# Cross-attention: one exponential ahead of each turned-tile copy on ScalarE in place of two

## The chip, the cores and the metric

The kernel runs on all 8 cores of one Trainium2 chip. Each core computes 2 of the 16 samples by itself, and no core waits for another. The time is the device time in microseconds (us) of the slowest core.

## The reference

A decoder of two layers on `x` [16, 128, 512] with a context `ctx_2048` of the same shape. Each layer is three blocks with a residual sum and a layer norm behind each:

```
x = _layernorm(x + _L0_attn_ref(x, ...))
x = _layernorm(x + _L0_xattn_ref(x, ctx_2048, W_q, W_kv, W_out, b_out))     # the change is here
x = _layernorm(x + _L0_ffn_ref(x, ...))
x = _layernorm(x + _L1_attn_ref(x, ...))
x = _layernorm(x + _L1_xattn_ref(16, 128, 512, w, u, x, ctx_2048))
x = _layernorm(x + _L1_ffn_ref(x, w1, w2))
```

The block that the change touches is the cross-attention of the first layer: 8 heads of width 64, for each sample

```
q = xs @ W_q;  k, v = split(cs @ W_kv)
attn = softmax(einsum('bhqd,bhkd->bhqk', q * scale, k))
out = einsum('bhqk,bhkd->bhqd', attn, v) @ W_out + b_out
```

with 512 queries and 512 keys (the feature axis of `x` and of the context is the sequence here), all in f32.

## The kernel before

The program is a row of blocks, one for each part of the decoder; a barrier of all engines stands between two of them (line 507 is the end of the cross-attention's block). Inside a block every engine has its own instruction list, written out by loops in Python and run in that order; engines wait for each other by semaphores only.

**Units, steps, pairs.** The cross-attention works on 8 units (2 samples x 4 pairs of heads). A unit has 4 steps `t`, one for each 128 queries, so there are 32 steps, and a step has two halves `e` = 0 and 1, one for each head of the pair. The loop on every engine goes over `p`, from -2 to 19, and takes two steps at a time; "pair p" below is one turn of this loop. In pair p TensorE computes the scores of the steps 2p+2 and 2p+3 (ahead) and turns the steps 2p and 2p+1 (now), so the pairs -1 to 14 have scores and the pairs 0 to 15 have turns.

**What happens to a half step.** TensorE writes 128x512 scores into one of four PSUM banks, `xs00`, `xs01` (even steps, e = 0, 1), `xs10`, `xs11` (odd steps) (`scores`, L625). VectorE takes the row maximum (`maxima`, L733). ScalarE computes the exponential into the SBUF tile `px` with the row sums in `xsum` (`exps`, L683); this frees the `xs` bank. VectorE inverts the sum (`inverse`, L738). GpSimd multiplies (L817, `px`). TensorE transposes the four 128x128 blocks into a bank `xt0` for e = 0 or `xt1` for e = 1 (`turn`, L633). ScalarE copies `xt0` into `pT` (`turned`, L677) and VectorE copies `xt1` (`turned`, L743); this frees the bank for the next step, since there is one `xt` bank for each half. Two pairs later TensorE multiplies by the values (`weigh`, L648) into `xo`, ScalarE copies it to `oT` (`output`, L701), and a projection `y` follows (L611), added up by VectorE (L760, L763).

**Projections between.** A table `SLOTS` puts the projections of queries (`q`, L607), keys (`k`, L605), values (`v`, L609) and the output (`y`) into a pair at one of three places: EARLY (ahead of both turns), MIDDLE (between the two turns) and LATE (behind them). The pairs differ by this: 0 and 2 have a `q` MIDDLE and nothing EARLY; 1 and 11 have a `k` MIDDLE and nothing EARLY; 3, 5, 7, 9 have a `v` EARLY and a `k` LATE; 4, 6, 8, 10, 12 have a `y` EARLY and a `q` MIDDLE (12: `y` and `q` too); 13 and 15 have none; 14 has a `y` EARLY. ScalarE copies each `q` (L693) and the even `v` (pairs 3 and 7; L695) out of PSUM, VectorE each `k` (L753) and the odd `v` (pairs 5 and 9; L755).

**What sets the order.** ScalarE's list in a pair is: `output`, the exponentials, the EARLY copies, the first turned tile, exponentials, the MIDDLE copies, the second turned tile, the LATE copies. VectorE's is: three maxima, EARLY, the first turned tile, the fourth maximum, three reciprocals, MIDDLE, the second turned tile, the fourth reciprocal, LATE. TensorE's is: both scores, EARLY, turn, MIDDLE, turn, LATE, two `weigh` steps.

Of the kernel before, what the change touches and what calls it, by code (L numbers as in the profile page):

```python
# [499 lines left out]
def layer0_cross_attention(nc, dram, x1, x2, cross, cross_in, d1, d1_in, d2, d2_in, early, early_in, W, second_in, ident):  # L500
# [6 lines left out]
    with ExitStack() as ctx:  # L507
# [69 lines left out]
        def at(p, place):  # L577
            return SLOTS.get(p, ([], [], []))[place]
# [5 lines left out]
        @block.sync  # L584
        def _(sp):
            sp.dma_start(early["vectors"][:], dram["vectors"]).then_inc(early_in["vectors"], 16)
            sp.dma_start(early["square"][:], dram["agg"]).then_inc(early_in["agg"], 16)
            sp.dma_start(early["d1b"][:], dram["d1b"]).then_inc(early_in["d1b"], 16)
            sp.dma_start(d1[:], dram["d1"]).then_inc(d1_in, 16)
            sp.dma_start(W["gate"][:], dram["gate"]).then_inc(second_in, 16)  # L590
            sp.dma_start(W["columns1"][:], dram["columns1"]).then_inc(second_in, 16)
            sp.dma_start(W["rows1"][:], dram["rows1"].to_broadcast([128, 5 * D])).then_inc(second_in, 16)
            sp.dma_start(d2[:], dram["d2"]).then_inc(d2_in, 16)
# [78 lines left out]
        @block.scalar  # L672
        def _(act):
            def turned(t):
                u, i = divmod(t, 4)
                act.wait_ge(xt[0].filled, xt[0].full(0, f"t{t}"))
                act.activation(pT[:, u % 2, 0, :, i * 128:(i + 1) * 128], xt[0].t[:].rearrange("p (m q) -> p m q", m=4), ACT.Copy)\  # L677
                    .then_inc(xt[0].drained, 1)

            def exps(t, e):  # L680
                bank = xs[t % 2][e]
                act.wait_ge(x_max[e], t + 1)
                act.activation(px[:, t % 4, e, :], bank.t[:], ACT.Exp, bias=xmax[:, t % 4, e:e + 1],  # L683
                               accum_out=xsum[:, t % 4, e:e + 1]).then_inc(bank.drained, 1)

            def keep(use):
                kind, n = use[0], int(use[1:])
                bank = proj_bank[use]
                if use in BY_VECTOR or kind in BY_VECTOR:
                    return  # L690
                act.wait_ge(bank.filled, bank.full(0, use))
                if kind == "q":
                    act.activation(q[:, n % 2, :], bank.t[:], ACT.Copy, scale=float(DX) ** -0.5).then_inc(bank.drained, 1)  # L693
                else:
                    act.activation(v[:, n // 4, n % 4, :], bank.t[:], ACT.Copy).then_inc(bank.drained, 1)  # L695

            def output(u):
                act.wait_ge(xo.filled, xo.full(0, f"o{u}"))
                if u >= 2:
                    act.wait_ge(xo.filled, xo.full(0, f"y{u - 2}"))  # L700
                act.activation(oT[:, u % 2, :], xo.t[:], ACT.Copy).then_inc(xo.drained, 1)  # L701

            for p in range(FIRST, LAST):
                ahead = 0 <= p + 1 < DOUBLES
                now = 0 <= p < DOUBLES
                if p >= 4 and p % 2 == 0 and (p - 4) // 2 < UNITS:
                    output((p - 4) // 2)
                if ahead:
                    exps(2 * p + 2, 0)
                    exps(2 * p + 2, 1)  # L710
                for use in at(p, EARLY):
                    keep(use)
                if now:
                    turned(2 * p)
                if ahead:
                    exps(2 * p + 3, 0)
                    exps(2 * p + 3, 1)
                for use in at(p, MIDDLE):
                    keep(use)
                if now:  # L720
                    turned(2 * p + 1)
                for use in at(p, LATE):
                    keep(use)

# [1265 lines left out]
```

## Time and profile before

| what | value |
|---|---|
| time, median of 3 runs | 468.93 us (467.28, 468.93, 488.41) |
| time of the profiled execution | 470.1 us |
| its span, slowest core (core 3) | 468.1 us |
| spans of all 8 cores | 462.7 to 468.1 us |
| mean granted TensorE clock of the cores | 0.909 to 0.913 |
| the cross-attention in the span | about 120 to 254.7 us |

The profile is of one execution. Its time is 2.0 us above the span of its slowest core, and 1.2 us above the median of the runs. The engines are PE (TensorE, with PEld for its weight loads), DVE (VectorE), ACT (ScalarE), POOL (GpSimd) and SP (the queue that issues DMAs). A row of the timeline gives the start, the time from the first start to the last end, the engine, the line, the operation with its tiles and the count; in brackets the time for which the engine had stood idle just before, and what ended that.

### The profile page before, as it was taken

The numbers are of one execution on the slowest core, as the hardware profiler recorded it, in microseconds if no ns is written. First come the engines' busy times: TensorE is split into PE (matmuls) and PEld (weight loads), VectorE is DVE, ScalarE is ACT, GpSimd is POOL, SyncE is SP. The second block draws the span as 40 slices with busy tenths as digits, with TensorE's granted clock in tenths as the row PEclk, the third lists the DMA queues.
The fourth block names the chain that finished last, engine by engine and source line by source line (L and its number), as shares of the span: only waits on it lengthen the run. The fifth ranks groups of instructions, "written<-read, shape, count | busy, mean of one in ns | idle before, by whom it ended". The sixth has DMA issues, their size and how long they took to land. (4 is left out here: it accounts for less than half of the span.)

```text
span 468.1 us, 6701 instructions; the slowest of 8 cores (462.7 to 468.1 us)
## 1 busy us (share of the span) xinstructions
PE 383.4 (82%) x2428; PEld 238.1 (51%) x2428; DVE 252.2 (54%) x557; ACT 184.8 (39%) x500; POOL 98.6 (21%) x176
## 2 busy tenths in 40 slices
PE   5989999998799999999975899998269797256554
PEld 5667767764244444445342666665159473254122
DVE  0135343433486675667541247764834743899763
ACT  2324322230276555656541463531221830902361
POOL 1101211111044424243421043331540001010001
PEclk9899999999899999999998799988759887578788
DMA  7997000000599500000000993500560000000001
GB/s 191 251 291 270 2 1 0 0 1 1 170 306 321 218 1 1 0 1 0 1 1 6 302 304 93 189 30 28 188 216 1 1 1 0 0 2 0 0 1 45
DMA packets 9463, 40.21 MB, mean 86 GB/s; under 512 B 1988, under 2 KB 3160, under 8 KB 6872
## 3 DMA queue, kind: packets, MB, share of 16 engines
q1 hardware_dynamic: 8600, 39.63, 27.2%
q8 instruction: 20, 0.33, 0.3%
q10 hardware_dynamic: 832, 0.17, 0.2%
q14 instruction: 11, 0.09, 0.1%
HBM read 39.26 MB, written 0.53 MB: 85 GB/s over the span
## 5 line engine op out<-in xcount | busy, mean ns | idle before, releaser
L817 POOL TENSOR_SCALAR px<-px,xinv 128x512 f32<-128x512 f32 x64 | 43.1, 691 | 75.4 <-DVE xinv L738 75.4
L683 ACT ACTIVATE px<-xs,xmax 128x512 f32<-128x512 f32 x64 | 43.7, 687 | 32.0 <-DVE xmax L733 32.0
L733 DVE TENSOR_REDUCE xmax<-xs 128x1 f32<-128x512 f32 x64 | 41.0, 683 | 26.9 <-PE xs L625 26.9
L633 PEld LDWEIGHTS xt<-identf,px 128*128 128x128 f32 x256 | 28.5, 141 | 21.4 <-issue 19.4
L633 PE MATMUL xt<-identf,px 128*128 128x128 f32 x256 | 34.2, 275 | 3.8 <-ACT pT L677 3.4
L625 PE MATMUL xs<-kx,qx 64*128 64x512 f32 x128 | 31.8, 615 | 0.7 <-ACT qx L693 0.7
L648 PE MATMUL xo<-pT,vx 128*64 128x512 f32 x128 | 30.8, 604 | 0.9 <-DVE x L763 0.9
L397 ACT ACTIVATE pa<-pa,amax 128x128 f32<-128x128 f32 x32 | 12.4, 390 | 45.9 <-DVE amax L466 45.9
L300 PE MATMUL y<-wo,oaT 128*128 128x512 f32 x64 | 29.0, 596 | 0.8 <-DVE oaT L474 0.8
L89 POOL TENSOR_SCALAR rstd<-moments 128x1 f32<-128x1 f32 x10 | 3.6, 364 | 117.5 <-DVE moments L1731 117.5
L493 POOL TENSOR_SCALAR pa<-pa,ainv 128x128 f32<-128x128 f32 x32 | 11.3, 372 | 74.9 <-DVE ainv L470 74.9
L743 DVE COPY pT<-xt 128x512 f32<-128x512 f32 x32 | 22.1, 690 | 8.8 <-PE xt L633 8.2
L625 PEld LDWEIGHTS xs<-kx,qx 64*128 64x128 f32 x128 | 11.0, 186 | 19.9 <-issue 19.0
L677 ACT ACTIVATE pT<-xt 128x512 f32<-128x512 f32 x32 | 19.1, 596 | 3.6 <-PE xt L633 3.6
L985 POOL TENSOR_SCALAR wb<-w_rows 128x2048 bf16<-128x2048 f32 x8 | 15.2, 1897 | 18.1 <-DVE w_rows L1186 9.8
L474 DVE COPY oaT<-ot 128x512 f32<-128x512 f32 x8 | 5.5, 691 | 23.6 <-PE ot L288 23.6
L1621 ACT ACTIVATE p_h<-p_h,pmax 128x128 f32<-128x128 f32 x32 | 12.3, 387 | 14.6 <-DVE pmax L1776 14.6
L300 PEld LDWEIGHTS y<-wo,oaT 128*128 128x128 f32 x64 | 11.5, 190 | 12.6 <-issue 11.5
L1080 PE MATMUL up<-d,tT 128*32 128x256 f32 x256 | 16.3, 412 | 0.0
L648 PEld LDWEIGHTS xo<-pT,vx 128*64 128x64 f32 x128 | 8.0, 136 | 15.9 <-issue 15.6
L419 DVE COPY kT<-pr 128x512 f32<-128x512 f32 x8 | 5.5, 691 | 18.3 <-PE pr L245 18.3
L240 PE MATMUL pr<-latT,wq 96*128 96x256 f32 x64 | 14.5, 380 | 0.4 <-issue 0.4
(319 smaller groups left out, 798.2 us busy)
## 6 DMA issues: line engine op xcount, KB each, us to landing
d<-dram_d_in SPq DMA_DIRECT2D x2, 4096.0 KB, 28.9
w_rows<-dram_w_in SPq DMA_DIRECT2D x8, 1024.0 KB, 6.3
wo<-dram_wo_in SPq DMA_DIRECT2D x1, 3072.0 KB, 27.4
wo<-dram_wo_in SPq DMA_DIRECT2D x2, 1024.0 KB, 16.7
rows<-dram_rows_in SPq DMA_DIRECT2D x1, 1280.0 KB, 25.9
early_square<-dram_agg_in SPq DMA_DIRECT2D x1, 1024.0 KB, 7.0
gate<-dram_gate_in SPq DMA_DIRECT2D x1, 1024.0 KB, 21.8
early_square<-dram_bc_in SPq DMA_DIRECT2D x1, 1024.0 KB, 11.2
```

Source lines behind the costliest of these rows:

```text
L240: mm = pe.matmul(bank.t[:, j * B * T:(j + 1) * B * T], wq[:, c, n:n + DN], latT[:, c].rearrange("p b t -> p (b t)"), start=(c == 0), stop= ...
L300: mm = pe.matmul(y[b].t[:], oaT[:, b, h, :], wo[:, h, :], start=(h == 0), stop=(h == H0 - 1))
L625: pe.matmul(bank.t[:], q[own(e), u % 2, i * 128:(i + 1) * 128], k[own(e), u % 2, :], start=True, stop=True)\
L633: mm = pe.transpose(xt[e].t[:, m * 128:(m + 1) * 128], px[:, t % 4, e, m * 128:(m + 1) * 128], ident[:])
L648: mm = pe.matmul(xo.t[own(e), :], v[:, b, m, n:n + DX], pT[:, u % 2, e, m, :], start=(m == 0), stop=(m == 3))
L677: act.activation(pT[:, u % 2, 0, :, i * 128:(i + 1) * 128], xt[0].t[:].rearrange("p (m q) -> p m q", m=4), ACT.Copy)\
L683: act.activation(px[:, t % 4, e, :], bank.t[:], ACT.Exp, bias=xmax[:, t % 4, e:e + 1], accum_out=xsum[:, t % 4, e:e + 1]).then_inc(bank.dr ...
L733: dve.tensor_reduce(xmax[:, t % 4, e:e + 1], bank.t[:], X, ALU.max, negate=True).then_inc(x_max[e], 1)
L743: dve.tensor_copy(pT[:, u % 2, 1, :, i * 128:(i + 1) * 128], xt[1].t[:].rearrange("p (m q) -> p m q", m=4))\
L817: pool.tensor_scalar(tile, tile, xinv[:, t % 4, e:e + 1], 1.0, ALU.mult, ALU.mult).then_inc(x_norm[e], 1)
L985: pool.tensor_scalar(out[:], rows[k % 2][:], -MAGIC, 1.0, ALU.add, ALU.mult).then_inc(low, 1)
L1080: mm = pe.matmul(up[i][n * PAD:(n + 1) * PAD, 0:HALF], tT[:, c, :], d1[:, c, n * D + i * HALF:n * D + (i + 1) * HALF], start=(c == 0), sto ...
```

## The change

Inside a pair, ScalarE's four exponentials and two copies of turned tiles are written in another order; no instruction is added or taken away, and no other engine's list changes. Before, two exponentials stood ahead of each copy. Now the first copy has one ahead of it, the second copy has two between it and the first, and the last exponential stands behind the second copy (ahead of the LATE copies). Each exponential has moved behind what it was ahead of: the second behind the EARLY copies and the first turned tile, the fourth behind the MIDDLE copies and the second turned tile.

```
--- before
+++ after
@@ -707,18 +707,19 @@
                     output((p - 4) // 2)
                 if ahead:
                     exps(2 * p + 2, 0)
-                    exps(2 * p + 2, 1)
                 for use in at(p, EARLY):
                     keep(use)
                 if now:
                     turned(2 * p)
                 if ahead:
+                    exps(2 * p + 2, 1)
                     exps(2 * p + 3, 0)
-                    exps(2 * p + 3, 1)
                 for use in at(p, MIDDLE):
                     keep(use)
                 if now:
                     turned(2 * p + 1)
+                if ahead:
+                    exps(2 * p + 3, 1)
                 for use in at(p, LATE):
                     keep(use)
```

ScalarE, start of the stage: the end of pair -1 and pair 0, before. `xs00` to `xs11` are the score banks, `vx` the copy of a value projection, `qx` that of a query projection, `pT` the turned tile's copy.

```order
L683 ACTIVATE px,xsum<-xs11,xmax 128x512
L695 ACTIVATE vx<-pj 128x512
L683 ACTIVATE px,xsum<-xs00,xmax 128x512
L683 ACTIVATE px,xsum<-xs01,xmax 128x512
L677 ACTIVATE pT<-xt0 128x4x128
L683 ACTIVATE px,xsum<-xs10,xmax 128x512
L683 ACTIVATE px,xsum<-xs11,xmax 128x512
L693 ACTIVATE qx<-pj 128x512
L677 ACTIVATE pT<-xt0 128x4x128
```

The same place in the changed kernel.

```order
L695 ACTIVATE vx<-pj 128x512
L683 ACTIVATE px,xsum<-xs11,xmax 128x512
L683 ACTIVATE px,xsum<-xs00,xmax 128x512
L677 ACTIVATE pT<-xt0 128x4x128
L683 ACTIVATE px,xsum<-xs01,xmax 128x512
L683 ACTIVATE px,xsum<-xs10,xmax 128x512
L693 ACTIVATE qx<-pj 128x512
L677 ACTIVATE pT<-xt0 128x4x128
L683 ACTIVATE px,xsum<-xs11,xmax 128x512
```

The first copy of `xt0` and the copy of the queries have each moved ahead of one exponential, and the exponential of `xs11` is now the last of its pair; in pair -1, which has no turns, it has moved behind the copy of a value projection.

ScalarE, pairs 13 and 14, before: pair 13 has no projection, and pair 14 begins with the copy `oT` of a finished unit.

```order
L683 ACTIVATE px,xsum<-xs00,xmax 128x512
L683 ACTIVATE px,xsum<-xs01,xmax 128x512
L677 ACTIVATE pT<-xt0 128x4x128
L683 ACTIVATE px,xsum<-xs10,xmax 128x512
L683 ACTIVATE px,xsum<-xs11,xmax 128x512
L677 ACTIVATE pT<-xt0 128x4x128
L701 ACTIVATE oT<-xo 128x512
```

The same place in the changed kernel.

```order
L683 ACTIVATE px,xsum<-xs00,xmax 128x512
L677 ACTIVATE pT<-xt0 128x4x128
L683 ACTIVATE px,xsum<-xs01,xmax 128x512
L683 ACTIVATE px,xsum<-xs10,xmax 128x512
L677 ACTIVATE pT<-xt0 128x4x128
L683 ACTIVATE px,xsum<-xs11,xmax 128x512
L701 ACTIVATE oT<-xo 128x512
```

Each copy of a turned tile is one exponential earlier in the list, and `oT` keeps its place behind all four exponentials of the pair ahead of it.

## Rows read from the trace of the kernel before

**Rows 1.** Busy time by stretch: TensorE, its weight loads, VectorE, ScalarE, GpSimd, clock, DMA share, GB/s.
```profile
120.00:254.70 134.70, 123.96 (x576) 57.74 (x576) 82.61 (x186) 73.34 (x180) 44.53 (x68) 0.98 0.27 89
254.70:360.00 105.30, 86.07 (x954) 62.86 (x955) 55.84 (x161) 34.82 (x86) 32.62 (x44) 0.84 0.47 151
```
**Rows 2.** Who waited for whom, 125 to 250 us: total us, times, longest.
```profile
PE xt L633 <- ACT pT L677: 3.4, 7, 1.0
...
PE xs L625 <- ACT qx L693: 0.7, 1, 0.7
```
**Rows 3.** Timeline of pair 13, from the first exponential to the second turn.
```profile
226.19 0.69 ACT L683 ACTIVATE px<-xs,xmax 128x512 f32<-128x512 f32 x1 [2.30 <-DVE xmax L733]
...
226.22 1.09 PE L633 MATMUL xt<-identf,px 128*128 128x128 f32 x8
...
227.35 0.69 DVE L743 COPY pT<-xt 128x512 f32<-128x512 f32 x1
...
227.53 0.59 ACT L677 ACTIVATE pT<-xt 128x512 f32<-128x512 f32 x1
...
228.26 1.06 PE L633 MATMUL xt<-identf,px 128*128 128x128 f32 x8 [0.96 <-ACT pT L677]
```
**Rows 4.** Timeline of ScalarE, pair 0.
```profile
132.12 0.69 ACT L683 ACTIVATE px<-xs,xmax 128x512 f32<-128x512 f32 x1 [1.42 <-DVE xmax L733]
...
132.80 0.68 ACT L683 ACTIVATE px<-xs,xmax 128x512 f32<-128x512 f32 x1
133.37 0.20 ACT L683 ACTIVATION_READ_ACCUMULATOR px<-xs,xmax 128x1 f32 x1
133.46 0.60 ACT L677 ACTIVATE pT<-xt 128x512 f32<-128x512 f32 x1
133.94 0.70 ACT L683 ACTIVATE px<-xs,xmax 128x512 f32<-128x512 f32 x1
...
135.28 0.60 ACT L693 ACTIVATE qx<-pj 128x512 f32<-128x512 f32 x1
```
**Rows 5.** Timeline of TensorE, pair 0 and the start of pair 1.
```profile
133.08 1.02 PE L607 MATMUL pj<-x,wqx 128*128 128x512 f32 x2
134.20 1.07 PE L633 MATMUL xt<-identf,px 128*128 128x128 f32 x8
135.93 1.99 PE L625 MATMUL xs<-kx,qx 64*128 64x512 f32 x8 [0.67 <-ACT qx L693]
```
**Rows 6.** Timeline of pair 3, from the value copy to the scores of pair 4.
```profile
150.95 0.59 ACT L695 ACTIVATE vx<-pj 128x512 f32<-128x512 f32 x1
151.43 0.60 ACT L677 ACTIVATE pT<-xt 128x512 f32<-128x512 f32 x1
151.68 0.69 DVE L743 COPY pT<-xt 128x512 f32<-128x512 f32 x1 [0.91 <-PE xt L633]
...
152.17 1.06 PE L633 MATMUL xt<-identf,px 128*128 128x128 f32 x8 [0.53 <-ACT pT L677]
...
154.14 0.69 DVE L753 COPY kx<-pj 128x512 f32<-128x512 f32 x1
...
155.90 1.99 PE L625 MATMUL xs<-kx,qx 64*128 64x512 f32 x8
```
**Rows 7.** Timeline of pair 4: turns, the first turned copy, the query projection.
```profile
158.78 1.04 PE L633 MATMUL xt<-identf,px 128*128 128x128 f32 x8
...
159.41 0.60 ACT L677 ACTIVATE pT<-xt 128x512 f32<-128x512 f32 x1 [0.18 <-PE xt L633]
...
159.65 1.02 PE L607 MATMUL pj<-x,wqx 128*128 128x512 f32 x2
...
160.51 1.04 PE L633 MATMUL xt<-identf,px 128*128 128x128 f32 x8
```
**Rows 8.** Timeline of pair 9: its two turns.
```profile
197.38 1.04 PE L633 MATMUL xt<-identf,px 128*128 128x128 f32 x8
...
198.75 1.16 PE L633 MATMUL xt<-identf,px 128*128 128x128 f32 x8 [0.34 <-ACT pT L677]
```

More of the change, by code:

```diff
@@ L709, in _ @@
                     exps(2 * p + 2, 0)
-                    exps(2 * p + 2, 1)
                 for use in at(p, EARLY):
@@ L715, in _ @@
                 if ahead:
+                    exps(2 * p + 2, 1)
                     exps(2 * p + 3, 0)
-                    exps(2 * p + 3, 1)
                 for use in at(p, MIDDLE):
@@ L721, in _ @@
                     turned(2 * p + 1)
+                if ahead:
+                    exps(2 * p + 3, 1)
                 for use in at(p, LATE):
```

## The prediction

> **What bounds the kernel now.** I read the table by stretches first. In the cross-attention TensorE is busy for 123.96 of 134.70 us, ScalarE for 73.34 and VectorE for 82.61 [rows 1]. So TensorE sets the pace, and a change to ScalarE's order can only give back time for which TensorE stands still because of ScalarE. The table of waits has that time: TensorE waits for a copy of a turned tile 7 times, 3.4 us in all, and once for the copy of the queries, 0.7 us [rows 2]. The third view is the timeline, pair by pair, for the waits that this table leaves out because two matmuls seem to touch: the second turn of pair 0 starts 1.12 us behind the query projection (133.08 to 134.20) [rows 5], that of pair 4 only 0.86 us (159.65 to 160.51) [rows 7]. The missing 0.26 us is a hidden wait for `xt0`, since ScalarE's copy of it ran from 133.46 to 134.06 [rows 4]; the same 1.12 stands in four pairs (0, 1, 2 and 11, those with a projection between the turns and none ahead). The shown waits are short too, as a matmul's modelled end lies behind the start of what could follow: in pair 9 the turns start 1.37 us apart (197.38 to 198.75) where eight transposes take 0.86, a loss of 0.51 behind a shown 0.34 [rows 8]. By starts the seven waits are 4 x 0.51 (pairs 5, 9, 14, 15) + 2 x 0.71 (3, 7: the shown 0.53 [rows 6] and the same 0.17 on top) + 1.18 (13: 226.22 to 228.26, less 0.86 [rows 3]) = 4.6 us. With 0.7 for the queries and 4 x 0.26 all that ScalarE's order could free is 6.4 us, 1.4% of the time. That is the ceiling.
>
> **The intervals I use.** One exponential with its sum occupies ScalarE for 0.67 us (132.12, 132.80, then 133.46) and its bank is free 0.77 us after its start (the accumulator read ends at 133.57); a copy occupies it for 0.48 us (133.46 to 133.94) and ends 0.60 us after its start [rows 4]. `xt0` can be copied 0.63 us after a turn starts (158.78 to 159.41, where ScalarE stood waiting) [rows 7]. TensorE starts into a freed bank 0.14 us behind the copy's end (151.43 + 0.60 = 152.03 to 152.17), and the scores come 0.05 us behind the end of the copy they need (135.88 to 135.93) [rows 4 to 6]. A half turn is 0.43 us, half of 0.86.
>
> **Pairs 4, 6, 8, 10, 12: nothing.** The copy there waited for TensorE, not behind an exponential [rows 7]. The moved exponential starts 0.48 us later and TensorE does not need its bank before the next scores.
>
> **Pairs 5, 9, 14, 15: nothing.** TensorE waits for the copy, but the 1.37 us are the round trip itself: 0.63 to the copy, 0.60 for it, 0.14 back [rows 7, 8]. The copy was already started at once; an earlier place in the list doesn't help.
>
> **Pair 13: 0.51 us.** The copy stood behind two exponentials, 226.19 and 226.86, and started at 227.53. `xt0` was ready at 226.22 + 0.63 = 226.85. With one exponential ahead it starts at 226.86, ends at 227.45, and the second turn can start at 227.59 in place of 228.26. Its other half needs VectorE's copy of `xt1`, which ends at 228.04 whatever ScalarE does; so that half starts at about 228.18 and not at 228.26 + 0.43 = 228.69 [rows 3]. 0.67 us are freed on ScalarE, 0.51 arrive at TensorE.
>
> **Pair 11: 0.16 us.** The same shape with a key projection between the turns. The hidden wait is 0.26 as in pair 0, and again VectorE's copy (behind a layer-norm step there) is late next; I take 0.16 and keep 0 and 0.26 as its ends.
>
> **Pairs 3 and 7: 0.1 us each.** Here a value copy stands between the exponentials and the turned tile. The value bank is filled only about when ScalarE came to it (150.95) [rows 6], so taking an exponential away gains 0.14 us at most; VectorE's copy ends at 152.37 and lets the second half start at about 152.51, against 152.60 before. So 0.1, not the 0.53 that the wait shows.
>
> **Pairs 0 to 2: 0.67 us.** Pair 0: the copy moves from 133.46 to 132.89 (one exponential ahead, and 0.1 us lost because in pair -1 the last exponential now follows a copy and VectorE's reciprocal and key copy follow that). The second turn starts at 133.94. The query copy has three exponentials ahead in place of four: 134.70 to 135.30, so the next scores start at 135.35 in place of 135.93, gain 0.58 [rows 4, 5]. But their second step needs the bank of the last exponential, which now starts behind both copies at 135.66 and frees it at 136.43; TensorE wanted it at 135.35 + 0.86 = 136.21 and starts at 136.5. This takes 0.3 back and leaves 0.29. Pair 1: the hidden 0.26 is freed, gain 0.55; the same bank comes 0.14 late, leaving about 0.42. Pair 2: again 0.26, gain 0.68. From there two `weigh` steps (1.9 us) stand ahead of the scores and the bank is in time. I carry 0.67.
>
> **The sum.** 0.67 + 2 x 0.1 + 0.16 + 0.51 = 1.54 us. The tail of the stage and the blocks behind the barrier move up by as much: DMA has a share of 0.47 in the next stretch [rows 1], but its weight loads are issued inside that block, behind the same barrier. 470.1 - 1.5 = 468.6 us for the profiled execution; that execution was 1.2 us above the median, so 468.93 - 1.5 = 467.4 us.
>
> **What the moved exponentials cost.** In pair 3 the second one stood right ahead of the value copy (150.95 - 0.67 = 150.28) and will stand behind the turned tile's (151.77), 1.5 us later; the last one about 0.6 us later. Behind the last on VectorE stand its reciprocal and, in pairs 3, 5, 7 and 9, the key copy. I reckon that copy from 154.14 to about 154.57, ending at 155.26; the scores that need it start at 155.8 [rows 6]. Slack 0.4 to 0.6 us, so nothing, while the cover lasts. GpSimd's last tile of a pair then ends some 2 us ahead of its turn.
>
> **Rivals.**
> *Slower: the key copy gets late.* The Trainium skill ("TensorE: Matmul & The Clock Gate", section "Architectural detail: the array is 16× 32×32, not 1× 128×128") says ScalarE and VectorE are strictly first in, first out; so an exponential whose maximum is ready stands behind a copy that waits for TensorE, and all of VectorE's list behind its reciprocal. The mechanism decides when the last exponential comes more than 0.6 us later than I reckon in pairs 3, 5, 7, 9. If it comes later by a whole exponential with its read (0.87 us), four pairs lose 0.3 to 0.5 us each and the second scores of pairs 1 and 2 another 0.87 each: 2 + 1.7 - 1.5 = 2.2 us slower, 471.1 us. For it: VectorE's list is dense and the slack is only half a microsecond. Against: ScalarE is busy for little over half of the stage, and its exponentials run at 0.67 us, in order, wherever their maxima are ready. Chance 0.12.
> *No change: one bank for each half is the bound.* What is freed on ScalarE is only handed to VectorE's copy and to the banks: pairs 0 and 1 give back all, pair 13 alone gains. 0 to 0.5 us, 468.7 us. For it: 4 of the 7 waits are pure round trips. Against: rows 3, where the copy is plainly late. Chance 0.2. The Trainium skill ("Perfetto Trace Analysis", section "Matmuls") asks that independent groups rotate through different PSUM banks so that the evacuation of one overlaps the next; by that rule only another bank removes these waits and no order does, and the 2.0 us of pairs 5, 9, 14 and 15 bear it out.
> *Faster than I say: all of the 6.4 us but the round trips goes*, as VectorE's copies turn out not to bind: 6.4 - 4 x 0.51 = 4.4 us, 464.5 us. For it: VectorE is busy for only 82.61 of 134.70 us [rows 1], so its copy might start earlier too. Against: its copy's end at 228.04 is in the row [rows 3]. Chance 0.08.
> My forecast, 0.6 to 2.5 us faster, has the remaining 0.6.
>
> **The numbers.** A measurement of this kernel tells about 2% (9.4 us) from no change. No case reaches it: the ceiling is 6.4 us, and the slower rival ends at +2.2. I leave 0.02 for faster (the clock is granted at 0.84 of full in the later stretch [rows 1] and could fall otherwise) and 0.03 for slower, 0.95 within. The range holds the forecast and the rivals, with the scatter of undisturbed runs (467.28 to 470.1): 464.0 to 471.1.
>
> **What would show it.** The 0.96 us wait of pair 13 falls to about 0.3 or 0.4; the waits of 0.34 stay; the wait for the copy of the queries at pair 1 falls to nothing or a tenth, and a wait of TensorE's second scores for an exponential appears in pairs 1 and 2. The scores of pair 3 start 0.7 us earlier after those of pair 0 and the stage is 1.5 us shorter on all cores alike. I am wrong if the scores of pairs 4, 6, 8, 10 wait for VectorE's key copy, or if the even pairs from 4 on take another time than before.

## The result, and the profile after

The changed kernel is a little faster: the ratio to the kernel before is 0.9933, with a 95% interval of 0.9909 to 0.9957. By the 2% bound that is no change. The profiled execution took 464.56 us at a span of 462.5 us, against 470.1 and 468.1 before. (The plain medians, 487.29 us over 21 runs and 471.69 us over 21 runs of before, can't be compared: many runs of either kernel fell into a slower state in which two or more neighbouring cores show a lower clock, and the ratio leaves those out.) A second comparison of the same kernel on another occasion, told below, gave 0.9971 (0.9944 to 0.9998).

**How long the stage takes.** The steadiest measure turned out to be the stretch from the scores of pair 0 to the first matmul of the next block. On each of the 8 cores it is 124.55 to 124.57 us before and 123.21 to 123.22 us after: 1.34 us less, to within two hundredths, everywhere. The forecast had 1.54. The rest of the span is less steady. The slowest cores of the two profiles are 5.6 us apart (468.1 and 462.5), and only 1.34 of that is the stage: 2.9 us are ahead of it, where core 3 of before began pair 0 at 130.23 and core 2 of the changed kernel at 127.33, although the work up to there is the same, and 1.4 are behind it.

The table of waits of the changed kernel, 120 to 250 us, with total, times and longest:

```profile
PE xt L633 <- ACT pT L677: 2.5, 7, 0.4
```

Seven waits of a turn for a turned tile's copy are left, as before [rows 2], but their sum has gone from 3.4 to 2.5 us and the longest from 1.0 to 0.4.

Pair 13 in the changed kernel, which answers to [rows 3], with the scores of pair 14 behind it:

```profile
222.45 0.69 ACT L683 ACTIVATE px<-xs,xmax 128x512 f32<-128x512 f32 x1 [2.24 <-DVE xmax L734]
...
223.17 0.60 ACT L677 ACTIVATE pT<-xt 128x512 f32<-128x512 f32 x1
223.61 0.69 DVE L744 COPY pT<-xt 128x512 f32<-128x512 f32 x1
...
223.92 1.16 PE L633 MATMUL xt<-identf,px 128*128 128x128 f32 x8 [0.34 <-ACT pT L677]
...
226.87 1.99 PE L625 MATMUL xs<-kx,qx 64*128 64x512 f32 x8
```

The first turn of this pair is at 222.48, so the copy starts 0.69 us behind it in place of 1.31, and the second turn 1.44 us in place of 2.04. The eight transposes now take 1.16 us and not 1.06: they stop half way for VectorE's copy, which ends at 224.30. From the scores of pair 13 (220.56) to those of pair 14 it is 6.31 us against 6.82 before.

ScalarE and TensorE at the start of the stage, the change's weak place, which answers to [rows 4, 5]:

```profile
129.94 0.60 ACT L677 ACTIVATE pT<-xt 128x512 f32<-128x512 f32 x1
130.18 1.02 PE L607 MATMUL pj<-x,wqx 128*128 128x512 f32 x2
...
131.04 1.04 PE L633 MATMUL xt<-identf,px 128*128 128x128 f32 x8
...
131.76 0.60 ACT L693 ACTIVATE qx<-pj 128x512 f32<-128x512 f32 x1
...
132.24 0.61 ACT L677 ACTIVATE pT<-xt 128x512 f32<-128x512 f32 x1
132.42 2.38 PE L625 MATMUL xs<-kx,qx 64*128 64x512 f32 x8 [0.34 <-ACT qx L693]
132.72 0.72 ACT L683 ACTIVATE px<-xs,xmax 128x512 f32<-128x512 f32 x1
...
137.49 2.30 PE L625 MATMUL xs<-kx,qx 64*128 64x512 f32 x8
```

From the query projection to the second turn it is now 0.86 us (130.18 to 131.04) in place of 1.12: the hidden wait is gone. But the eight score matmuls of pairs 1 and 2 take 2.38 and 2.30 us where all other pairs have 1.99. Nothing is printed in brackets there, since the group's first matmul did not wait; its second step did, for the bank that the exponential of 132.72 was reading.

Pair 3, which answers to [rows 6]:

```profile
147.42 0.60 ACT L695 ACTIVATE vx<-pj 128x512 f32<-128x512 f32 x1 [0.42 <-PE pj L609]
147.92 0.59 ACT L677 ACTIVATE pT<-xt 128x512 f32<-128x512 f32 x1
148.30 0.69 DVE L744 COPY pT<-xt 128x512 f32<-128x512 f32 x1 [0.91 <-PE xt L633]
...
148.65 1.11 PE L633 MATMUL xt<-identf,px 128*128 128x128 f32 x8 [0.39 <-ACT pT L677]
...
151.12 0.67 DVE L754 COPY kx<-pj 128x512 f32<-128x512 f32 x1
```

The value copy now waits for its own bank, 0.42 us, as the forecast said. The key copy ends at 151.79 and the scores that need it start at 152.42, so 0.6 us of slack are left.

### The profile page after: what moved, and what is told of

It is laid out like the page before. It is cut to its first block and busy times, and to the rows that moved or that the text cites. A ratio compares the mean times of both kernels' runs of the same rounds, so it can differ in the third digit from the quotient of the medians.

```text
span 462.5 us, 6701 instructions; the slowest of 8 cores (461.4 to 462.5 us)
## 1 busy us (share of the span) xinstructions
PE 384.3 (83%) x2428; PEld 238.2 (52%) x2428; DVE 252.9 (55%) x557; ACT 184.0 (40%) x500; POOL 98.9 (21%) x176
## 5 line engine op out<-in xcount | busy, mean ns | idle before, releaser
L625 PE MATMUL xs<-kx,qx 64*128 64x512 f32 x128 | 32.3, 618 | 0.5 <-ACT qx L693 0.3
L625 PEld LDWEIGHTS xs<-kx,qx 64*128 64x128 f32 x128 | 10.9, 185 | 20.4 <-issue 19.8
L1081 PE MATMUL up<-d,tT 128*32 128x256 f32 x256 | 18.0, 444 | 0.0
```

The source lines that it names most:

```text
L625: pe.matmul(bank.t[:], q[own(e), u % 2, i * 128:(i + 1) * 128], k[own(e), u % 2, :], start=True, stop=True)\
L1081: mm = pe.matmul(up[i][n * PAD:(n + 1) * PAD, 0:HALF], tT[:, c, :], d1[:, c, n * D + i * HALF:n * D + (i + 1) * HALF], start=(c == 0), sto ...
```

## The experiments

All of them are read by two numbers: the ratio to the kernel before, and the stage as defined above. "Behind" is the rest of the span, from the first matmul of the next block to the end, for each of the 8 cores of the profiled execution (for before against itself, of the four cores that had the full clock in the stage); its code is the same in every kernel here.

| kernel | stage, us | behind: mean of 8 cores (lowest to highest), us | ratio (95%) |
|---|---|---|---|
| before | 124.56 | 212.1 (210.8 to 213.5) | |
| changed | 123.22 | 211.5 (211.1 to 212.0) | 0.9933 (0.9909 to 0.9957) |
| changed, again | 123.22 | 211.7 (211.2 to 212.5) | 0.9971 (0.9944 to 0.9998) |
| before, against itself | 124.56 | 213.2 (212.6 to 213.7; four cores) | 1.0 (0.9964 to 1.0036) |
| changed, padded | 123.87 | 215.8 (213.4 to 216.8) | 1.0077 (1.0054 to 1.01) |
| last exponential ahead of the second copy | 122.52 | 211.3 (209.1 to 212.6) | 0.9922 (0.9894 to 0.9951) |
| first copy's move only | 123.18 | 211.8 (210.8 to 213.8) | not given |
| last exponential's move only | 124.00 | 211.7 (211.1 to 213.5) | 0.9959 (0.9922 to 0.9996) |
| key projection between the turns | 120.50 | 211.5 (211.1 to 213.2) | 0.9881 (0.9801 to 0.996) |
| the same, again | 120.5 to 122.7 | 212.2 (210.3 to 215.5) | 0.9914 (0.9882 to 0.9947) |
| changed, busy into the barrier | 123.38 | 210.6 (207.4 to 212.0) | 0.9961 (0.9928 to 0.9993) |
| padded and busy | 124.0 to 125.7 | 212.1 (207.6 to 216.2) | 1.004 (1.0015 to 1.0064) |
| key projection and busy | 120.7 to 122.8 | 210.1 (206.5 to 214.3) | 0.9894 (0.9859 to 0.9928) |

And by pair, the distance in us from the scores of one pair to those of the next, on one core each (starts of L625 rows subtracted). Pairs 4, 6, 8, 10 and 12 have 7.45 in every kernel, 5 and 9 have 8.08 unless said.

| kernel | pair 0 | 1 | 2 | 3 | 7 | 11 | 13 |
|---|---|---|---|---|---|---|---|
| before | 5.70 | 4.96 | 6.83 | 8.18 | 8.18 | 6.83 | 6.82 |
| changed | 5.09 | 5.07 | 6.85 | 8.08 | 8.07 | 6.68 | 6.31 |
| last exponential ahead of the second copy | 5.09 | 4.67 | 6.54 | 8.08 | 8.07 | 6.67 | 6.31 |
| first copy's move only | 5.76 | 4.68 | 6.54 | 8.08 | 8.08 | 6.67 | 6.31 |
| last exponential's move only | 5.03 | 5.07 | 6.82 | 8.18 | 8.17 | 6.82 | 6.83 |
| key projection between (5: 7.62, 9: 7.63) | 5.08 | 4.68 | 6.54 | 7.53 | 7.53 | 6.68 | 6.32 |

**The two kernels once more.** No edit.

> The changed kernel once more. In the profiles the stretch from the scores of pair 0 to the first matmul of the next block is 124.56 us before and 123.22 us after on all eight cores, 1.34 us less, while the comparison of many runs says 0.9933, 3.1 us. Theory S (the stage is all): the true gain is the 1.34 us of the stage, the rest is scatter of the blocks behind it; ratio about 0.997. Rival L (more behind the stage): the blocks behind it also get shorter when they start earlier or otherwise; ratio 0.993 again, and the time from the first matmul of the next block to the end is shorter than before by 1 to 2 us on most cores. Both: stage 123.22 again.

> The kernel before against itself, as a measure of what the comparison can tell. Theory S: the ratio lies within 0.003 of 1, and its interval is about as wide as that of the changed kernel, so that 0.9933 against an expected 0.997 is near what scatter gives. Rival L: within 0.001 of 1. Stage 124.56 on all cores.

The changed kernel gave 0.9971 and the stage 123.22 again; before against itself gave 1.0, which fits both theories, with an interval of 0.7% in width. So a single comparison can be off by what the change is worth. The repetition gave the ratio of theory S, the first comparison had given that of rival L, and both intervals hold 0.995. The time behind is 212.45 us in the mean of the 12 core records of before and 211.61 in the 16 of the changed kernel; it got shorter by 0.8, less than rival L's 1 to 2.

**The padded kernel.** At the end of VectorE's list:

```
+            for n in range(2):
+                dve.tensor_copy(px[:, n, 1, :], px[:, 2 + n, 0, :])
```

> The changed kernel with two more copies of 128x512 on VectorE (about 1.3 us, results unused) as the last work of the stage, so that the next block starts as late as before. Theory S: what the order gave is spent, ratio 1.000. Rival L in its first form (the later blocks are shorter because they start earlier): also 1.000, with the time behind the stage as in the kernel before. Rival L in its second form (the order itself makes the later blocks shorter): about 0.996.

Neither theory held. The two copies took 0.76 us and not 1.3, so the stage, at 123.87, is still 0.69 us shorter than before. And yet the kernel is 0.77% slower than the one before, about 3.6 us: the blocks behind, whose code is untouched, take 4.6 to 5.3 us more than in the changed kernel (211.5 in the mean) on six of eight cores, and about 2 more on the other two. The granted clock says where. First the last stretches of core 0 of the padded kernel, then those of core 1 of the kernel before; busy time of PE, PEld, DVE, ACT and POOL, and behind them the clock:

```profile
400.00:430.00 30.00, 16.67 (x83) 14.00 (x84) 26.86 (x36) 9.02 (x13) 2.19 (x4) 0.73 0.00 1
430.00:457.00 27.00, 18.20 (x71) 8.23 (x73) 16.61 (x42) 12.85 (x21) 0.78 (x2) 0.63 0.03 10
```

```profile
400.00:430.00 30.00, 18.34 (x84) 14.16 (x84) 27.25 (x37) 9.66 (x17) 2.19 (x4) 0.67 0.00 1
430.00:457.00 27.00, 17.03 (x84) 7.38 (x84) 17.34 (x44) 13.24 (x22) 0.78 (x2) 0.87 0.03 10
```

In the last 27 us the clock is granted at 0.63 of full in one and 0.87 in the other. Half of full is the 1.2 GHz level, so the padded core spends most of this matmul-heavy stretch at it. The six padded cores that lost most all have 0.63 there and the other two 0.81, where the eight cores of the changed kernel have 0.84 to 0.87. The same matmuls show it one by one, padded first:

```profile
L1593 PE MATMUL bank<-w2q,pT_hq x31: 378/634/635, 445.4 to 460.7; 128*128 128x512 bf16 x31
```

```profile
L1590 PE MATMUL bank<-w2q,pT_hq x32: 379/379/634, 443.9 to 456.4; 128*128 128x512 bf16 x32
```

(the durations are minimum, median and maximum in ns). The median goes from 379 to 634 ns; in the changed kernel (core 1) it is 379 too. Counted from the first matmul behind the barrier, padded core 0 and that core are level at 126 us, 0.5 us apart at 171, and 5.3 apart at the last of these matmuls. So the blocks behind have several lengths, by how the clock's low stretches fall on their work. Whether the copies, the later start or the longer idling moved those stretches, this run doesn't say.

**The last exponential ahead of the second copy.** ScalarE's pair becomes:

```
                 for use in at(p, MIDDLE):
                     keep(use)
+                if ahead:
+                    exps(2 * p + 3, 1)
                 if now:
                     turned(2 * p + 1)
-                if ahead:
-                    exps(2 * p + 3, 1)
```

> The change with one difference: the last exponential of a pair stands behind the MIDDLE copies but ahead of the second turned copy. In the profile of the changed kernel the scores of pairs 1 and 2 take 2.38 and 2.30 us where others take 1.99: their second step waits for the bank of the last exponential. Theory B (that wait is the price of the last exponential's place): both fall to 1.99, pair 0 to pair 3 takes 0.4 to 0.7 us less than the 17.01 of the changed kernel, all else stays, stage about 122.6. Rival K (the second turned copy, now 0.67 us later, becomes what the next turn waits for): no gain or a loss in pairs 0 to 2, and new waits of turns in the pairs with no EARLY work. Ratio 0.995 to 0.997 by B, 0.997 to 1.0 by K.

Theory B, closely. The score groups of pairs 1 and 2 are back at 1.99:

```profile
133.31 1.99 PE L625 MATMUL xs<-kx,qx 64*128 64x512 f32 x8 [0.34 <-ACT qx L693]
137.98 1.99 PE L625 MATMUL xs<-kx,qx 64*128 64x512 f32 x8
```

The stage is 122.52 us, 0.70 less than in the change; pairs 1 and 2 give 0.40 and 0.31. The bank was the price, and the second turned copy can wait: nothing asks for `xt0` before the next pair's turn. The ratio, 0.9922, is below theory B's 0.995 to 0.997, as the first comparison of the changed kernel was below what its stage gives.

**Each half of the change alone.** First the second exponential's move without the last one's, then the reverse:

```
first copy's move only:   exp 00 | EARLY | turned | exp 01, exp 10, exp 11 | MIDDLE | turned
last one's move only:     exp 00, exp 01 | EARLY | turned | exp 10 | MIDDLE | turned | exp 11
```

> One half of the change alone: the second exponential behind the first turned copy, but the last exponential at its old place right behind the third (ahead of the MIDDLE copies). Stage = scores of pair 0 to the first matmul of the next block (before 124.56, changed 123.22). Theory F (the first copy's place earns it): pairs 3 and 7 gain 0.1 each, pair 11 0.15, pair 13 0.51 as in the changed kernel; in pair 0 the copy of the queries still has four exponentials ahead, so the scores of pair 1 wait for it as before (0.67) and only the hidden 0.26 of pairs 1 and 2 come back: stage 123.2. Rival Q (the last exponential's place earns a good part, by freeing the copy of the queries): stage 123.7 or more.

> The other half alone: both first exponentials ahead of the first turned copy as before, the last one behind the second turned copy as in the change. Theory F: only the wait for the copy of the queries at pair 1 shrinks (by up to 0.67), of which the late bank of the last exponential takes about 0.3 back; pairs 3, 7, 11 and 13 stay as before with waits of 0.53 and 0.96; stage 124.2 to 124.3. Rival Q: stage 123.9 or less.

The first half alone gives a stage of 123.18 us, 1.38 less than before and a trace better than the whole change. Pairs 3, 7, 11 and 13 have exactly the gains of the change, so these are the first copy's place and nothing else. It leaves the wait for the queries, which grows from 0.67 to 1.01 us since the turn ahead of it now comes earlier:

```profile
134.79 1.99 PE L625 MATMUL xs<-kx,qx 64*128 64x512 f32 x8 [1.01 <-ACT qx L693]
```

The second half alone gives 124.00 us, 0.56 less, between what F (124.2 to 124.3) and Q (123.9 or less) said: pair 0 gains 0.67, pair 1 loses 0.11 as its second scores wait for the bank:

```profile
133.02 2.38 PE L625 MATMUL xs<-kx,qx 64*128 64x512 f32 x8
138.09 2.21 PE L625 MATMUL xs<-kx,qx 64*128 64x512 f32 x8
```

1.38 and 0.56 make 1.94, the change has 1.34. The difference is the price of the bank. In the second half alone the score groups of pairs 1 and 2 are longer by 0.39 and 0.22 us, but this falls together with the hidden waits of those pairs: from their projection to the second turn it is 0.86 and 0.89 us there in place of 1.12, and pair 1 loses only 0.11. The change has removed the hidden waits by the first copy's place, so the bank's 0.39 and 0.31 show in full. With the last exponential behind the query copy, but ahead of the turned one, the gain is 2.04.

**The key projection between the turns.** On top of the last order, the placement of keys:

```
-            slot(2 * u - 3, LATE if SLOTS.get(2 * u - 3) else MIDDLE, f"k{u}")
+            slot(2 * u - 3, MIDDLE, f"k{u}")
```

> The order of the run with the last exponential ahead of the second copy (stage 122.52), and the key projections of pairs 3, 5, 7, 9 between the two turns in place of behind them. Theory R (the waits that no order of ScalarE removes are the round trip to the one bank of each half, and TensorE's work between two turns covers it): these four pairs go from 8.08 to about 7.5 us, the waits of 0.34 to 0.39 of a turn for a turned copy fall from seven to three (pairs 13, 14, 15), stage 120.2 to 120.4. Rival V (the bank of the value projection, which the key projection then needs 0.86 us earlier, becomes the wait): the pairs stay at 8.0 and TensorE waits for the copy of the values instead.

> The version with the key projections between the turns once more, since its interval was wide (0.980 to 0.996). Stage 120.51 us on all cores against 124.56 before, 4.05 us less. Theory S (what is gained in the stage arrives in the time): ratio 0.988 to 0.991, time behind the stage 211 to 213.5 us as in the kernels before and after. Rival G (the blocks behind give part back): ratio 0.993 or more.

Theory R. Pairs 3 and 7 fall to 7.53 us, 5 and 9 to 7.62 and 7.63, and only three of the waits remain:

```profile
PE xt L633 <- ACT pT L677: 1.0, 3, 0.3
```

The stage is 120.50, 2.0 us less from one line; it is a shade over the 120.2 to 120.4 expected. By the stage alone, 4.05 us, the ratio would be 0.9914, and the intervals of both runs (0.9881 and 0.9914) hold that. But in the second run the stage was not the expected 120.51 on all cores: it was 120.5 on two and up to 122.7 on the others. The longer ones have a lower clock in pairs 0 to 2, and all of their extra time lies there. First core 4, then core 6 of that run:

```profile
131.40:142.20 10.80, 10.80 (x51) 6.01 (x50) 8.52 (x19) 7.79 (x20) 5.38 (x8) 0.81 0.96 275
```

```profile
131.50:141.30 9.80, 9.46 (x55) 5.57 (x54) 8.92 (x22) 8.10 (x22) 5.44 (x9) 1.00 1.00 340
```

From the scores of pair 1 to those of pair 3 it takes 13.30 us on core 4 and 11.22 on core 6, so the granted clock of 0.81 costs these two pairs 2.1 us. The DMA share is as high on the core that kept its clock. Cores next to each other show nearly the same stage length (4 and 5: 122.67 and 122.64; 6 and 7: 120.51 and 120.50). All three kernels profiled on this occasion have such cores, and none of the changed ones profiled on the occasions before.
**Busy into the barrier.** At the end of TensorE's list of the changed kernel:

```
+            pe.wait_ge(pj.drained, pj.read(0, uses[-1]))
+            for _ in range(16):
+                pe.matmul(pj.t[:, 0:128], ident[:], ident[:], start=True, stop=True)
```

> The changed kernel with 16 more 128x128 matmuls on TensorE (about 3.4 us, results unused) behind its last projection of the stage, where it otherwise stands idle until the next block. Stage length stays 123.22. In the profiles the time from the next block's first matmul to the end is 210.8 to 216.8 us, going with the granted clock: it is 0.5 of full from about that matmul on for 6 to 10 us. Theory C (the clock behind the barrier follows TensorE's idling ahead of it, and this is where the padded kernel lost 4 us more than its padding): the clock stays at full across the barrier and the time behind is shorter than 211.6 us (mean of 16 core records of the changed kernel) by 1 to 3 us. Rival N (the blocks behind set their clock by their own idling, and scatter by themselves): 211 to 212 us as before.

> The padded kernel (two extra copies on VectorE ahead of the barrier, stage 123.87, time behind it 213.4 to 216.8 us) with 19 unused matmuls on TensorE behind its last projection, which fill the idling. Theory C (the padded kernel lost 4 us behind the barrier because its longer idling took the clock down earlier and in another rhythm): stage about 123.9 to 124.0, time behind back to 207 to 212 us, ratio 0.996 to 0.999. Rival D (the two copies themselves, or the later start, lengthen the blocks behind): 213 to 217 us again, ratio 1.005 or more.

> The same version with the 16 unused matmuls into the barrier. Theory C: stage 120.6 to 120.7 us, clock at full across the barrier, time behind shorter by about 1 us in the mean of the cores, the slowest core little changed; ratio 0.986 to 0.990, the fastest of all. Rival N: no better than the version without them, 0.989 to 0.992.

The clock does what theory C says. In the changed kernel TensorE stands idle for 3.71 us ahead of the next block's first matmul, in core 3 of this one for 0.30. Core 1 of the changed kernel, then core 3 of the one with 16 unused matmuls:

```profile
250.00:252.00 2.00, 1.75 (x8) 1.55 (x8) 0.01 (x1) 0.60 (x1) 0.99 (x5) 0.57 0.39 74
252.00:262.00 10.00, 8.71 (x50) 6.62 (x49) 2.85 (x18) 5.96 (x15) 0.90 (x2) 0.74 0.96 337
```

```profile
250.00:252.00 2.00, 1.06 (x8) 0.86 (x8) 0.31 (x3) 1.09 (x2) 0.99 (x5) 1.00 0.55 90
252.00:262.00 10.00, 8.48 (x68) 6.21 (x72) 4.04 (x28) 5.28 (x14) 1.19 (x4) 1.00 1.00 393
```

With the matmuls the clock stays at full across the barrier (0.97 to 1.00 on all eight cores from 252 to 262 us), where it otherwise falls to the 1.2 GHz level for some us (0.68 to 0.74 as the mean of this stretch, and 0.50 from 250 to 258 us on core 2). They also make the stage 0.16 us longer than the expected 123.22. The time behind is 1.0 us shorter in the mean, but from 207.4 to 212.0 by core, and the slowest core sets the result: the ratio, 0.9961, is no better than that of the changed kernel. On four of the five cores that stay above 211 us the clock falls later instead, to 0.72 to 0.74 from 262 to 274 us, where the changed kernel has 0.86. Core 1 of the changed kernel (211.1 us behind), then core 7 of this one (211.6):

```profile
262.00:274.00 12.00, 11.15 (x140) 6.53 (x143) 5.37 (x21) 5.06 (x14) 4.98 (x4) 0.86 0.84 257
```

```profile
262.00:274.00 12.00, 11.14 (x117) 6.58 (x121) 5.54 (x22) 6.22 (x14) 4.13 (x4) 0.73 0.98 323
```

Core 3, the one with 207.4, has 1.00 in the same stretch. The padded kernel with busy matmuls came back from 215.8 to 212.1 us behind, with two cores still above 215, and to a ratio of 1.004. The mean is near theory C's 207 to 212 us, the ratio near rival D's 1.005 or more. Its stage, 124.0 to 125.7 us, was also longer than the 123.9 to 124.0 expected, on the occasion on which such longer stages showed. So idling ahead of the barrier is probably part of what the padding cost; how large a part stays open. With the key projection the busy matmuls give 210.1 us behind in place of 212.2, again on longer stages (120.7 to 122.8, expected 120.6 to 120.7), and a ratio of 0.9894, which the 0.9914 without them, from the same occasion, can't be told from.

## Why the prediction was right or wrong

The forecast was 1.5 us less than before, with 0.95 for no change by the 2% bound. The stage moved by 1.34 us and the comparison says 3.1 us (2.0 to 4.3) once and 1.4 us (0.1 to 2.6) again. The sign and the mechanism were right; the forecast lies in the second interval and a little under the first. The profiled execution, 464.56 us against a forecast of 468.6, is no test of it, since most of its 5.5 us lie outside the stage. By its steps:

- **TensorE sets the pace and only its waits can be won: right.** Every microsecond of the 1.34 is in pairs where a wait for ScalarE stood.
- **Pairs 4, 6, 8, 10, 12, nothing: right** (7.45 throughout). **Pairs 5, 9, 14, 15, nothing, as the wait is a round trip: right** (8.08 in 5 and 9, the 0.34 waits unchanged), and the key projection between the turns showed that work on TensorE covers it.
- **Pair 13, 0.51: right to the hundredth**, VectorE's copy being late next: ScalarE's copy and the second turn came 0.05 and 0.07 us later than reckoned (0.69 and 1.44 behind the first turn, for 0.64 and 1.37), which VectorE's copy hides. **Pair 11, 0.16: 0.15. Pairs 3 and 7, 0.1 each: 0.10 and 0.11.**
- **Pairs 0 to 2, 0.67: the mis-sized term; it was 0.48.** The query copy gained what was reckoned (pair 0: 5.09 against an expected 5.12). The step that failed in size is the release of the last exponential's bank. I took 0.77 us to the end of the accumulator read and 0.05 to the matmul, 0.82 in all. In the trace the exponential starts at 132.72 and its accumulator read ends at 133.53 (133.29 + 0.24), 0.81 us later, and the matmul of the second scores starts at 133.67, another 0.14 later: 0.95 in all. So the hand-back to TensorE is the 0.14 us that I used for the turns. The 0.86 us to the second scores was wrong too: where nothing waits they start 0.97 behind the first (130.23 and 131.20 in before). So they came 0.28 late here, and the first matmul behind the stop took 0.11 longer to make way for the next. In two pairs the bank cost 0.39 and 0.31 where I had 0.3 and 0.14.
- **The sign I named for the query copy was wrong**: its wait at pair 1 was to fall "to nothing or a tenth" and shows 0.34, half of before. By the forecast's own reckoning (second turn at 133.94, scores at 135.35, against 0.97 us where nothing waits) 0.4 had to remain; the number I wrote did not follow from it.
- **The key copy's slack, 0.4 to 0.6 us: 0.6, and not used up.** The slower rival did not come.
- **"The tail of the stage and the blocks behind move up by as much": not shown.** They move, but by lengths of their own. This is the assumption that the prediction did not price: in before the blocks behind differ by up to 2.7 us between cores of one execution, twice what the change is worth. The repetition shows 1.4 us, so the 3.1 of the first comparison can't simply be put down to the change. Yet of the six comparisons of kernels with a shorter stage and no unused work, four gave a ratio 0.003 to 0.004 below what their stage alone gives, and two gave just that (0.9971 and 0.9914). Whether the time gains more than the stage stays open.

The rival "one bank for each half is the bound" was wrong as the main story, for pair 13 and pair 11 gained, but right for the rest: its cure by other means took 2.0 us off the stage. The rule of the Trainium skill ("Perfetto Trace Analysis", section "Matmuls") wants the evacuation of one group to overlap the next group's matmuls. The trace agrees: with a key projection between the turns 8.08 us went to 7.53. The prediction read from it that only another bank removes these waits; that move in TensorE's own list did it here, and no run tried a further bank.

## What to carry to other kernels

Where two engines share a short chain through a single buffer, count the round trip first (here 1.37 us against 0.86 of work): no order of the consumer's list beats it, but any independent work of the producer between the two fills does. When an instruction is moved back in a list, ask what it releases as well as what it computes: the exponential's result had slack, its bank did not. And measure a change of 0.3% in the stage it touches, over all cores, since the whole time gave 3.1 us once and 1.4 the next time for the same kernel.

## What the runs showed of the hardware that was not expected

- The same stage took the same time to 0.05 us on all cores and in separate executions (124.56 before, 123.22 after), as long as the clock was at full. With a clock of 0.81 in its first pairs it was up to 2.2 us longer on some cores of one execution, beside others that kept the full clock. The untouched blocks behind it, with low stretches of the clock in them, ranged from 206.5 to 216.8 us.
- Two unused copies of 0.76 us ahead of a barrier cost the kernel about 5 us against the same kernel without them (1.0077 against 0.9971 on the same occasion), most of it in the last 50 us of the span, where one group of matmuls went from 379 to 634 ns.
- Sixteen unused matmuls kept the clock at 0.97 to 1.00 across a barrier behind which it otherwise showed 0.68 to 0.74, and brought 1.0 us in the mean of the cores but nothing on the slowest.
